# New engine orders in one step of a software-pipelined decoder kernel, with activation tables loaded early, two value buffers, epsilon added on GpSimd and the routing table cleared in steps 6 to 9

**Profile.** The page is one execution under the profiler, slowest core; times in us unless marked ns, Lnnn a source line. Parts: engine busy times, 40 slices in busy tenths (PEclk is TensorE's granted clock), DMA queues, the critical chain, the costliest instruction groups (busy, mean ns, idle before and its releaser), DMA issues.

```text
span 698.7 us, 13708 instructions
## 1 busy us (share of the span) xinstructions
PE 537.8 (77%) x4771; PEld 392.8 (56%) x4772; DVE 385.4 (55%) x1203; ACT 308.8 (44%) x614; POOL 187.6 (27%) x340
## 2 busy tenths in 40 slices
PE   2667878888888889798897989997766089999800
PEld 1434626565555565556555566565455089999800
DVE  2346266665756648666475866565632434444465
ACT  1331544546455463554635546456311246666400
POOL 2001112131221221212322222323333424444432
PEclk9788689999999999999999999999876579999955
DMA  3899994706347073461725528234500111111041
GB/s 89 226 243 282 278 279 152 220 21 209 108 118 211 19 220 88 138 186 36 229 68 162 178 52 230 105 100 169 189 16 19 35 43 51 48 45 45 31 120 57
DMA packets 33990, 89.36 MB, mean 128 GB/s; under 512 B 6144, under 2 KB 19200, under 8 KB 33680
## 3 DMA queue, kind: packets, MB, share of 16 engines
q1 hardware_dynamic: 29776, 83.31, 41.4%
q0 software_dynamic: 2144, 4.41, 1.9%
q10 hardware_dynamic: 2016, 0.92, 0.4%
HBM read 74.91 MB, written 13.70 MB: 127 GB/s over the span
## 4 chain that ended last, share of the span: by engine, by line
PE 57%; ACT 14%; DVE 13%; issue 9%; POOL 4%; DMA 2%; SPq 1%; POOLq 0%; DVEq 0%; ACTq 0%
PE ps L525 12%; PE ps L743 9%; PE ps L510 7%; PE ps L750 5%; PE ps L518 4%; PE ps L644 3%; ACT L855 2%; DVE keys L1041 2%; ACT L779 2%; PE ps L704 2%; ACT aP L779 2%; PE ps L534 2%; ACT c_h L855 2%; PE ps L719 2%; POOL routed L437 1%
## 5 line engine op out<-in xcount | busy, mean ns | idle before, releaser
L419 POOL TENSOR_TENSOR rstd<-vare,minus_half 128x1 f32<-128x1 f32 x96 | 52.9, 552 | 306.4 <-DVE vare L905 306.4
L525 PE MATMUL ps<-big,PT 125*64 125x128 f32 x1536 | 102.5, 288 | 5.1 <-ACT w_d_qT L766 3.0
L525 PEld LDWEIGHTS ps<-big,PT 125*64 125x64 f32 x1536 | 89.4, 144 | 20.1 <-issue 15.8
L770 ACT ACTIVATE PT<-ps 125x512 f32<-125x512 f32 x80 | 46.2, 597 | 73.9 <-PE ps L518 73.9
L743 PE MATMUL ps<-big 128*128 128x128 f32 x560 | 70.4, 280 | 0.0
L518 PE MATMUL ps<-kc,P 128*125 128x128 f32 x384 | 60.3, 295 | 10.3 <-ACT P L806 7.5
L743 PEld LDWEIGHTS ps<-big 128*128 128x128 f32 x560 | 67.4, 197 | 0.0
L518 PEld LDWEIGHTS ps<-kc,P 128*125 128x125 f32 x384 | 50.0, 198 | 17.0 <-ACT P L806 9.2
L869 ACT ACTIVATE big<-big 128x512 f32 x70 | 40.1, 621 | 33.3 <-PE ps L743 32.7
L510 PE MATMUL ps<-big,w_d_qT 128*64 128x500 f32 x192 | 52.1, 626 | 0.0
L510 PE MATMUL ps<-big,w_b_xT 128*64 128x500 f32 x192 | 50.6, 607 | 0.0
(11 more groups left out here) (189 smaller groups left out, 981.3 us busy)
## 6 DMA issues: line engine op xcount, KB each, us to landing
big<-in_ctx_T SPq DMA_DIRECT2D x16, 1500.0 KB, 8.1
big<-in_ctx SPq DMA_DIRECT2D x16, 1344.0 KB
mbc<-mask_scaled SPq DMA_DIRECT2D x32, 375.0 KB, 5.6
routed<-zeros SPq DMA_DIRECT2D x4, 1935.0 KB, 25.5
big<-in_moe_T SPq DMA_DIRECT2D x2, 3072.0 KB, 10.9
big<-in_ctx SPq DMA_DIRECT2D x16, 156.0 KB
big<-routed SPq DMA_DIRECT2D x35, 64.5 KB, 1.8
big<-expert_out SPq DMA_DIRECT2D x16, 128.0 KB, 2.2
```

The costliest lines, as they stand in the source:

```text
L419: nc.gpsimd.tensor_tensor(rstd[:, k:k + 1], vare[:, k:k + 1], minus_half[:], ALU.pow).then_inc(rs[k], 1)
L525: m = nc.tensor.matmul(ps[HALF * b:HALF * (b + 1), 7, 0:128], PT[n][0:SP, c, HALF * b:HALF * (b + 1)], nat[i % U][0:SP, SC * b + c, :], st ...
L770: nc.scalar.activation(PT[n][0:SP, 4 * third:4 * third + 4, :].rearrange("p c t -> p (c t)"), ps[0:SP, bank, :], ACT.Identity).then_inc(s_ ...
```

**Old kernel.**

- time, median of 3 runs: 699.47 us (699.27 to 700.46)
- profiled execution, own time: 700.58 us
- its span: 698.7 us
- mean granted TensorE clock: 0.915
- busy in the span: TensorE, weight load, VectorE, ScalarE, GpSimd: 537.8, 392.8, 385.4, 308.8, 187.6 us
- chain that ended last, by engine: TensorE 57%, ScalarE 14%, VectorE 13%, issue 9%, GpSimd 4%, DMA 2%
- 340 to 380 us: TensorE, VectorE, ScalarE, GpSimd busy: 34.24, 23.15, 22.56, 10.84 us
- 340 to 380 us: granted clock, DMA share: 1.00, 0.50
- clearing `routed`: 4 DMAs of 1935 KB, 25.5 us from issue to landing

**Computes.**

```python
# attention: 16 heads of 8;  cross-attention: 1500 context rows, additive mask
x = _layernorm(x + _L0_attn_ref(x, qkv_w, qkv_b, proj_w, proj_b))
x = _layernorm(x + _L0_xattn_ref(x, ctx_1024, ctx_1024, mask))
x = _layernorm(x + _L0_ffn_ref(x, weight_fp8, bias, input_scale, weight_scale))   # x rounded to fp8 first
x = _layernorm(x + _L1_attn_ref(x, W1q, b1q, W2q, ...))   # q, k, v = gelu(x @ W1 + b1) @ W2 + b2; causal products
#    without softmax, followed by a layer norm of its own
x = _layernorm(x + _L1_xattn_ref(x, ctx_1024, Wq, bq, Wk, bk, Wv, bv))            # softmax over 1500 rows
x = _layernorm(x + _L1_ffn_ref(x, wg, bg, Wgate, Wup, Wdown))   # 8 experts, the best 2 for each token, hidden 512
```

**Change tried.** It reorders work inside a step and changes five more things:

- TensorE: the first half of `mix(0)` is placed between the two `turn_heads` calls. ScalarE: the `c_qk` copies stand ahead of the Exp of `aP`, and the third copy of turned scores ahead of `a_xT`. VectorE: the norm L_L, `keys` and `values` stand ahead of `heads` and `a_on`; the scaling of norm L_A stands behind the masked maximum of the scores; a part of the routing moves from the end of one step to the next one.
- ScalarE runs a one-column Gelu behind the Exp of `P[0]` and a one-column Exp behind the Gelu of `c_h`; nothing reads what they write.
- `values` has two buffers, taken in turn by tile.
- Epsilon is added by GpSimd just before the power; VectorE does it no more in the steps, so each norm has one signal less there (all waits on these signals are renumbered).
- The four clearings of `routed` are issued in steps 6 to 9, where they were issued in steps 0 to 3.

The diff, without hunks that only renumber waits ("..." marks them):

```diff
--- before
+++ after
@@ -149,6 +149,7 @@
         pool_nudge = sb("pool_nudge", [128, U])
+        table = sb("table", [128, 2])
         mask_dram = nc.dram_tensor("mask_scaled", (B, S), F32, kind="Internal").ap()
@@ -179,7 +180,7 @@
         VW = 2 * H * (D + 1) + 4 * (D + 1)
-        values = sb("values", [2 * N, VW])
+        values = [sb(f"values{n}", [2 * N, VW]) for n in range(2)]
         twice = sb("twice", [128, 4 * N])
@@ -267,7 +268,7 @@
         ln = [sem(f"vl_{n}") for n in range(6)]
-        LN_OF = {L_A: 5, L_X0: 5, L_F: 5, L_N: 4, L_L: 4, L_X1: 5}
+        LN_OF = {L_A: 4, L_X0: 4, L_F: 4, L_N: 3, L_L: 3, L_X1: 4}
         rs = [sem(f"g_rs{n}") for n in range(6)]
@@ -371,8 +372,8 @@
                     load_ctx(s - 1)
-                if s < T // U:
-                    clear_routed(s)
+                if 0 <= s - 6 < T // U:
+                    clear_routed(s - 6)
                 if s - 1 in (T, T + 1):
@@ -416,17 +417,20 @@
                 after(pool, ln[k], i, LN_OF[k] - 1, LN_OF[k])
+                nc.gpsimd.tensor_scalar(vare[:, k:k + 1], mv[:, k, 1:2], EPS, None, ALU.add).then_inc(rs[k], 1)
+                after(pool, rs[k], i, 1, 2)
                 nc.gpsimd.tensor_tensor(rstd[:, k:k + 1], vare[:, k:k + 1], minus_half[:], ALU.pow).then_inc(rs[k], 1)
 
 
             pool.wait_ge(w_a, W_A)
             for k in range(TOP):
                 nc.gpsimd.tensor_copy(sent[k][:, :, C:C + 1], kc[:, K_PLACE + T * k:K_PLACE + T * (k + 1)].unsqueeze(2))
-            nc.gpsimd.memset(values[:, 2 * H * (D + 1):], 0.0)
-            by_head = values[:, 0:2 * H * (D + 1)].rearrange("p (g h w) -> p g h w", h=2, w=9)
-            for par in range(2):
-                last = nc.gpsimd.tensor_copy(by_head[:, :, par, 8:9],
-                                             kc[0:2 * N, K_VM + par:K_VM + par + 1].unsqueeze(1).to_broadcast([2 * N, 16, 1]))
+            for v in values:
+                nc.gpsimd.memset(v[:, 2 * H * (D + 1):], 0.0)
+                by_head = v[:, 0:2 * H * (D + 1)].rearrange("p (g h w) -> p g h w", h=2, w=9)
+                for par in range(2):
+                    last = nc.gpsimd.tensor_copy(by_head[:, :, par, 8:9],
+                                                 kc[0:2 * N, K_VM + par:K_VM + par + 1].unsqueeze(1).to_broadcast([2 * N, 16, 1]))
             last.then_inc(setup, 1)
...
@@ -615,20 +619,22 @@
                     turn_heads(4, 0)
+                if live(i3):
+                    after(pe, s0_PT, i3, 2, 3)
+                    after(pe, ln[L_X1], i6, 1, 4)
+                    pe.wait_ge(nat_ld[i3 % U], 32 * (i3 // U + 1))
+                    mix(0, i3, 0)
+                if live(i1):
                     after(pe, s0_PT, i3, 3, 3)
                     turn_heads(3, 1)
-                if live(i3):
-                    after(pe, s0_PT, i3, 3, 3)
-                    after(pe, ln[L_X1], i6, 1, 5)
-                    pe.wait_ge(nat_ld[i3 % U], 32 * (i3 // U + 1))
-                    mix(0, i3, 0)
                 if live(i0):
                     after(pe, sa_xT, i0)
                     nc.tensor.matmul(ps[:, 5, 128:256], qkv_w[:, 0:C], W["a_xT"], start=True, stop=True).then_inc(pa_q, 1)
                 if live(i3):
+                    after(pe, s0_PT, i3, 3, 3)
                     mix(0, i3, 1)
                 if live(i0):
-                    after(pe, ln[L_N], i4, 4, 4)
+                    after(pe, ln[L_N], i4, 3, 3)
                     nc.tensor.matmul(ps[:, 6, 0:128], qkv_w[:, C:2 * C], W["a_xT"], start=True, stop=True)
@@ -642,7 +648,7 @@
                             m = nc.tensor.matmul(ps[HALF * b:HALF * (b + 1), 5, 3 * PAIR * c:3 * PAIR * (c + 1)],
-                                                 aPT[0:2 * N, c, HALF * b:HALF * (b + 1)], values[:, v:v + 3 * PAIR], start=True, stop=True)
+                                                 aPT[0:2 * N, c, HALF * b:HALF * (b + 1)], values[i1 % 2][:, v:v + 3 * PAIR], start=True, stop=True)
                     m.then_inc(pa_om, 1)
...
@@ -774,27 +780,27 @@
                     nc.scalar.activation(wf[:], wf[:], ACT.Identity, scale=cols[:, SWT:SWT + 1]).then_inc(wt_act, 1)
-                if live(i1):
-                    after(act, va_m2, i1, 2, 2)
-                    nc.scalar.activation(aP[:], aP[:], ACT.Exp, scale=SCALE_A).then_inc(sa_p, 1)
                 if live(i4):
                     after(act, pc_w2, i4)
                     for n, bias in enumerate((B2Q, B2K)):
                         ins = nc.scalar.activation(c_qk[:, n, :], ps[:, 6, 128 * n:128 * (n + 1)], ACT.Identity, bias=cols[:, bias:bias + 1])
                     ins.then_inc(sc_q2, 1)
+                if live(i1):
+                    after(act, va_m2, i1, 2, 2)
+                    nc.scalar.activation(aP[:], aP[:], ACT.Exp, scale=SCALE_A).then_inc(sa_p, 1)
                 if live(i3):
                     after(act, p0_pt, i3, 1, 3)
                     copy_turned(0, 3, 0, s0_PT)
                     after(act, p0_pt, i3, 2, 3)
                     copy_turned(0, 4, 1, s0_PT)
+                if live(i3):
+                    after(act, p0_pt, i3, 3, 3)
+                    copy_turned(0, 3, 2, s0_PT)
                 if live(i0):
                     after(act, pa_xt, i0)
                     nc.scalar.activation(W["a_xT"], ps[:, 5, 0:128], ACT.Identity)
                     src = ps[:, 5, 0:128].rearrange("p (b n) -> p b n", b=2)[:, :, 0:N].unsqueeze(2).to_broadcast([128, 2, 2, N])
                     nc.scalar.activation(twice[:].rearrange("p (b r n) -> p b r n", b=2, r=2), src, ACT.Identity).then_inc(sa_xT, 1)
-                if live(i3):
-                    after(act, p0_pt, i3, 3, 3)
-                    copy_turned(0, 3, 2, s0_PT)
                 if live(i1):
@@ -834,6 +840,8 @@
                                          scale=SCALE_X, accum_out=small[:, 0, 2:3]).then_inc(s0_p, 1)
+                if live(i3):
+                    nc.scalar.activation(table[:, 1:2], ones[:, 0:1], ACT.Gelu)
                 if live(i1):
...
@@ -854,6 +862,8 @@
                     ins.then_inc(sc_hg, 1)
+
+                    nc.scalar.activation(table[:, 0:1], ones[:, 0:1], ACT.Exp)
 
@@ -897,12 +907,10 @@
 
-                first = LN_OF[k] - 4
+                first = LN_OF[k] - 3
                 nc.vector.bn_stats(st6[:, k, :], src).then_inc(ln[k], 1)
                 after(dve, ln[k], i, first + 1, LN_OF[k])
                 nc.vector.bn_aggr(mv[:, k, :], st6[:, k, :]).then_inc(ln[k], 1)
-                after(dve, ln[k], i, first + 2, LN_OF[k])
-                nc.vector.tensor_scalar(vare[:, k:k + 1], mv[:, k, 1:2], EPS, None, ALU.add).then_inc(ln[k], 1)
 
@@ -917,7 +925,7 @@
 
-                after(dve, rs[k], i)
+                after(dve, rs[k], i, 2, 2)
                 nc.vector.tensor_scalar(out_ap, src, mv[:, k, 0:1], rstd[:, k:k + 1], ALU.subtract, ALU.mult).then_inc(ln[k], 1)
@@ -940,6 +948,12 @@
                 done(6, nc.vector.tensor_reduce(rank, ties, AX.X, ALU.add))
+
+            def route_places(g):
+
+                def done(n, ins):
+                    ins.then_inc(RS["dv"], 1)
+                    dve.wait_ge(RS["dv"], RN * (g + 1) + n)
                 for k in range(TOP):
@@ -963,13 +977,13 @@
 
-            def route(s):
-                if routing_in(s) is not None:
-                    g, piece = routing_in(s)
-                    if piece == 1:
-                        route_choice(g)
-                    elif piece == 2:
-                        route_rows(g)
+            def route(s, piece):
+                if routing_in(s) is not None and routing_in(s)[1] == piece:
+                    (route_choice if piece == 1 else route_rows)(routing_in(s)[0])
+
+            def route_early(s):
+                if routing_in(s) is not None and routing_in(s)[1] == 2:
+                    route_places(routing_in(s)[0])
 
...
@@ -997,6 +1011,7 @@
                     sum_and_stats(L_X1, i6, ps[:, 7, 256:384])
+                route_early(s)
                 if live(i4):
@@ -1027,6 +1042,19 @@
                     sum_and_stats(L_X0, i3, ps[:, 7, 0:128], small[:, 0, 3:4])
+                if live(i4):
+                    scaled(L_L, i4, tile(X, i4), W["c_z"])
+                if live(i0):
+                    after(dve, pa_kv, i0)
+                    for b in range(2):
+                        ins = nc.vector.scalar_tensor_tensor(
+                            keys[:, b], ps[:, 6, HALF * b:HALF * b + N].unsqueeze(1).to_broadcast([128, HG, N]), cols[:, BK:BK + 1],
+                            hm.unsqueeze(2).to_broadcast([128, HG, N]), ALU.add, ALU.mult)
+                    ins.then_inc(va_kv2, 1)
+                    vb = values[i0 % 2][:, 0:2 * H * (D + 1)].rearrange("p (g h w) -> p g h w", g=16, h=2)
+                    nc.vector.tensor_tensor(vb[:, :, :, 0:D], ps[0:2 * N, 6, 128:384].rearrange("p (g h d) -> p g h d", h=2, d=D),
```

(43 more changed lines are left out.)

**Effect.** New time over old: 0.9482, so faster.

The changed kernel takes 664.75 us (median of 4 runs, 663.39 to 665.96) against 699.97 us for the kernel before (699.27 to 701.75): a ratio of 0.9482, 95% interval 0.9457 to 0.9507, 35.2 us less. The profiled execution took 665.96 us, with a span of 664.0 us and a mean granted clock of 0.903.

What follows compares the result with a forecast made beforehand. TensorE with three waits (3.40 us) bounds a 29.36 us step. About 3.1 us in 12 full steps (37 us), plus some 12 us at both ends, less 1 to 2 us for norms: 48 us; forecast 653 us, range 640 to 670.

Steps and rivals of the forecast that it cites:

- three waits of TensorE: In a full step: 0.67, 1.39 and 1.34 us, 3.40 us together; all three should almost vanish.
- The full steps: 12 full steps of 29.36 us each gain about 3.1 us, 37 us in all.
- small waits: In a step: new small waits take perhaps 0.3 us.
- The wait for `c_qk`: TensorE's 1.34 us wait almost vanishes, as `c_qk` leaves a 1.28 us table load and 0.95 us Exp behind.
- Two value buffers and the transpose behind norm L_L: 1.39 us wait ahead of L656 almost vanishes; keys and values start while TensorE multiplies the old values.
- The wait for the third copy of turned scores: On TensorE: the first half of the mix fills this 0.67 us wait.
- Epsilon on GpSimd: One more GpSimd operation, about 0.4 us a norm; mostly off the path in full steps, partly on it at both ends.
- the strongest way to the other side: Longer norm chain through GpSimd bounds: 2.4 us in each of 16 steps, 38 us back, about 703 us; slower 0.04.
- late context loads: Context loads come late behind the moved clearings; with the 38 us of norms, about 703 us; no size of its own.
- The partly filled steps and the end: Partly filled steps at both ends gain some 12 us, less 1 to 2 us for the norms there.
- The filling steps: First steps, bound by engines, not loads; share the some 12 us gain forecast for partly filled steps at both ends.
- The clearings: Moved clearings cost little: DMA has room in the middle, and the first steps are bound by engines, not loads.

**Why the prediction was right, and where a step of it failed.**

The main cause of the measured outcome (699.97 us to 664.75 us, ratio 0.9482, interval 0.9457 to 0.9507) is that of three waits of TensorE in each full step of the pipeline, of 0.67, 1.39 and 1.34 us, the first two are gone and 0.22 us of the third is left, mostly by the new orders of work on TensorE, ScalarE and VectorE. A full step, measured from one first product with `c_qk` to the next, shrank from 29.36 to 26.00 us. Over the 11 such distances the changed kernel gained 36.27 us, and in all the rest it lost 1.57 us, which makes the 34.7 us between the two profiled spans. The prediction was 653 us, 640 to 670: the time lies 12 us above the forecast and inside the range, and no term of the forecast had allowed for those 12 us.

- **The full steps: right.** The prediction said that the three waits, 3.40 us together, would go and 0.3 us of small waits come, 3.1 us in each of 12 steps, 37 us. Measured were 36.27 us over 11 distances, 3.30 us each. No new small waits came between 120 and 380 us, and an old one of 0.17 us for `c_h` went. The reordering does most of it: with the three new orders alone, and one values buffer, the kernel took 676.72 us and a step 27.01 us, 2.35 of the 3.36 us.
- **The wait for `c_qk`: right, and the order alone is enough.** The prediction said that `c_qk` would no longer stand behind a 1.28 us load and a 0.95 us Exp. With the tables loaded on demand and the old order on ScalarE the wait came back at 1.35 us, a step took 27.37 us and the kernel 678.51 us. With the tables on demand and the new order, that wait stayed at 0.21 us, but a step took 26.80 us and the kernel 671.23 us. Whether the early tables would do it with the old order was not run. The prediction had not named what the early Exp table buys: it keeps the load out of the way of the turned scores, for which TensorE otherwise waits 0.49 us. The Trainium skill, "ScalarE: Activation LUTs", section "What ACT_TABLE_LOAD costs", gives about 1283 ns for the load; the traces agree, with 1.28 us. The same section adds a drain, for some 2.66 us in all; here GELU began 1.30 us after the start of its load (load at 336.72, `c_h` at 338.02 us in the trace before), and the load began 0.01 us after the copy ahead of it had ended, so the measurement decides, and the lower price is the one to use in this kernel.
```profile
336.43 0.28 ACT L766 ACTIVATE w_e_oT<-ps 128x128 f32<-128x128 f32 x1 [1.13 <-PE ps L723]
...
338.02 0.89 ACT L855 ACTIVATE c_h<-ps,cols 128x128 f32<-128x128 f32 x3
```
- **Two value buffers and the transpose behind norm L_L: the wait went, the reason was half wrong.** The prediction said that with two value buffers `keys` and `values` start while TensorE still multiplies the old values. With both buffers and the old order on VectorE the 1.38 us wait was back, a step took 27.12 us and the kernel 676.09 us; with one buffer and the new orders the wait was gone. In the new order `values` is written after `keys`, which take 1.27 us, and by then TensorE has finished with the old values: in the run with one buffer by 331.32 us, and the write began at 331.90 us. No gain of the second buffer is left in a full step.
- **The wait for the third copy of turned scores: right as far as shown.** The 0.67 us wait is gone from the trace. It was not undone alone. The step's 3.36 us less the parts that were undone (1.37 for ScalarE's order and tables, 1.12 for VectorE's order, 0.21 for epsilon) leave 0.66 us for it, if the parts add up.
- **Epsilon on GpSimd: mis-sized, and in the full steps with the wrong sign.** The prediction put it at 0.4 us a norm against the change, GpSimd's power less VectorE's addition. GpSimd's addition takes 0.22 us, not the power's 0.55, and from the start of `bn_stats` to that of the power are 0.91 us instead of 0.78, so 0.13 us. In the full steps it helps: VectorE has one operation less ahead of `values`, and TensorE's transpose, which needs them, comes 0.21 us earlier. With epsilon back on VectorE a step took 26.21 us instead of 26.00, and the kernel 668.19 us. So the strongest way to the other side, a longer chain of norms that gives 38 us back and 703 us in all, did not come about; 653 and 38 us make 691 us, and the other 12 us, for late context loads, had no working.
- **The partly filled steps and the end: this step failed.** The prediction expected 12 us there, less 1 to 2 us for norms. Measured was a loss of 1.57 us, and this is nearly all of the gap between 653 us and 664.75 us. It gave no working for the 12 us, which is about what the waits of a full step would make in four more steps. Each of these waits, though, is made by work on the newest tiles: `keys` and `values` of tile s, the Exp and `turn_heads` of tile s-1. When the pipeline drains, that work ends, and with it most of the waits. Timeline of TensorE in the kernel before, from the first product with `c_qk` in step 16 to that in step 17:
```profile
430.50 0.34 PE L593 MATMUL ps<-c_qk 128*64 128x64 f32 x4 [1.34 <-DVE w_c_v L1003]
...
439.01 0.33 PE L656 MATMUL ps<-kc,sent 128*128 128x128 f32 x1
...
448.63 0.94 PE L719 MATMUL ps<-w_c_xT,w 128*128 128x128 f32 x6 [0.38 <-ACT w_c_xT L766]
...
454.38 0.34 PE L593 MATMUL ps<-c_qk 128*64 128x64 f32 x4 [0.21 <-DVE w_c_v L1003]
```
  The last full wait ends at 430.50 us. Then L656 waits for nothing and L593 for 0.21 us, and this stretch takes 23.88 us without any change. In the changed kernel the same stretch takes 24.33 us (393.37 to 417.70 us). The 0.86 us ahead of L725 in it come from the early Gelu table, which loads from 410.31 to 411.59 us and stands ahead of the copy `c_xT` on ScalarE. The wait is 0.38 us in the kernel before (L719), 0.86 us in the changed kernel and 0.37 us in the changed kernel with its tables on demand. Timelines of TensorE in the latter two:
```profile
412.19 0.94 PE L725 MATMUL ps<-w_c_xT,w 128*128 128x128 f32 x6 [0.86 <-ACT w_c_xT L772]
```
```profile
417.41 0.94 PE L725 MATMUL ps<-w_c_xT,w 128*128 128x128 f32 x6 [0.37 <-ACT w_c_xT L772]
```
  In the next two stretches this wait is 0.48 us and nothing in the changed kernel, and nothing before. The other waits are traded there and not won: before, TensorE waits 0.69 us for a copy of turned scores in each, and 0.39 and 0.76 us ahead of L656; in the changed kernel the first is gone, but ahead of L662 it waits 1.31 and 1.30 us. The three stretches from step 16 to 19 took 69.13 us before, 69.74 us with the change, and 69.3 to 71.2 us in the six other kernels. From the first product with `c_qk` in step 19 to the end the changed kernel lost 1.82 us, and 1.38 us of it lie in the first stretch: up to the first product of the last mix (L525, now L529) it took 29.09 instead of 27.71 us, at a granted clock of 0.67 instead of 0.78, with TensorE busy for 18.40 instead of 16.46 us. Why the clock is lower there was not tried.
- **The filling steps: 0.86 us up to step 5, where the prediction expected a good part of the 12 us.** They lost at first, and the trace shows this as TensorE's clock. Between 37 and 50 us the granted clock was 0.99 before and 0.74 after, means of its two levels (1.00 is 2.4 GHz, 0.50 is 1.2 GHz). Timeline of TensorE before, then after:
```profile
39.03 1.06 PE L510 MATMUL ps<-big,w_b_xT 128*64 128x500 f32 x4
40.02 0.49 PE L670 MATMUL ps<-proj_w,w_a_oT 128*128 128x128 f32 x2
40.44 1.90 PE L510 MATMUL ps<-big,w_b_xT 128*64 128x500 f32 x8
44.49 0.98 PE L704 MATMUL ps<-keys,w_a_qT 64*64 64x448 f32 x8 [2.15 <-DVE small L1065]
```
```profile
39.30 1.56 PE L514 MATMUL ps<-big,w_b_xT 128*64 128x500 f32 x4
40.79 0.80 PE L676 MATMUL ps<-proj_w,w_a_oT 128*128 128x128 f32 x2
41.51 2.68 PE L514 MATMUL ps<-big,w_b_xT 128*64 128x500 f32 x8
46.12 1.40 PE L710 MATMUL ps<-keys,w_a_qT 64*64 64x448 f32 x8 [1.93 <-DVE small L1079]
```
  The same four rows take 0.50, 0.31, 0.78 and 0.42 us longer, 2.01 us, and the transpose of step 3's input begins 2.04 us later (51.85 against 49.81 us). From there to the first product with `c_qk` in step 4 the changed kernel wins 1.62 us back, and in the next step 1.28 us more: up to step 5 it is 0.86 us ahead.
- **The clearings: right, as far as the spread allows.** The prediction gave them little cost. With the clearings in steps 0 to 3 again the kernel took 663.47 us, against 664.75 us, with executions from 660.47 to 667.26 us, and a plain step stayed at 26.00 us.

**What to carry to other kernels.**

In a software pipeline, price a wait by the tiles whose work causes it, and count only the steps in which those tiles are live: here the gain was 3.30 us over each of 11 full distances and nothing in all the others together. Before a second buffer, try the order: here the write of `values` came 0.58 us after the last product with the old ones. Where a producer finishes just as TensorE asks for it, even a 0.15 us operation ahead of it is worth moving to an engine that waits: it was worth 0.21 us a step. A table that is loaded early pays where the engine waits anyway (0.80 us of a full step) and costs where it does not (0.48 us in the first draining step).

**What was not expected of the hardware.**

- The granted clock in the first steps falls at different times in kernels that differ little. Between 37 and 50 us its mean was 0.98 to 0.99 in four kernels: the one before the change, the changed one with VectorE's old order, with ScalarE's old order and tables on demand, and with the early clearings. It was 0.74 in the other four: the changed kernel, the three orders alone, the tables on demand, and epsilon on VectorE. The idle time of TensorE that ended at 39 us was 1.22 to 1.29 us in the first four and 1.59 to 1.72 us in the others. It is the products just ahead of it, the attention outputs of step 2, that differ: 1.73 to 1.81 us in the first four, 1.14 to 1.27 us in the others, against 1.14 us in the full steps. So in the others the clock had come back earlier, and it fell once more. The orders of the engines do not decide this, as the kernel with the early clearings has the same ones as the changed kernel.
- The Trainium skill, "TensorE: Matmul & The Clock Gate", section "What's actually happening", says that the clock rests throttled and that activity releases it. The trace agrees in so far as the changed kernel had 0.50 from 28 to 36 us, with TensorE busy for 5.12 of 8 us, and 1.00 from 120 to 390 us, with TensorE busy for 261.94 of 270 us. In the first 24 us, however, the profile puts the clock at 1.00, while the eight scores products with `keys` (L710) took 1.77 us at 14.22 us and 0.98 us at 332.09 us; there the durations say more than the clock.
- In the four executions of the changed kernel the time goes with the mean clock: 665.87 and 665.96 us at 0.903, 663.39 and 663.64 us at 0.907.
- A one-column addition on GpSimd takes 0.218 us, a one-column power 0.563 us (means of 96 each in the changed kernel).
